# A state-space layer before a feed-forward layer: load and projection order, pack building, tap shifts and the C product rearranged

## What was changed

- x and W_in are loaded in another order; the first window's weight tiles 0 to 2 are projected before the statistics of the second window, tile 3 after them. The first window begins 16 positions later.
- The in-projection of tile 6 and of tiles 0 to 3 for the last window stand ahead of the packs. The packs are built in 14 steps, one after each eviction of the in-projection of tiles 4 to 15, in two buffers; a cast is issued one step after its product.
- The tap shifts are no DMA copies any more: eight matmuls with a 0/1 matrix for each half of 512 positions pick and add the taps on 16 partitions, ScalarE copies the sum, and the C product sums over 16 partitions.
- The 16 C products of the first half stand by fours after pack groups 2 to 5 of the last window, those of the second half by fours after out-projection tiles 1 to 4.
- In the out-projection the statistics matmuls come half a tile later, and the second pass of the norm beside it goes in steps of two tiles, not four.

```diff
-AW = [(0, 368), (368, 728), (728, 1088)]
+AW = [(16, 368), (368, 728), (728, 1088)]
+A0 = AW[0][0]
-SW = 1040
+SW = 1031
...
-    d_cw = nc.dram_tensor("c_w_rep", [128, 2048], F32, kind="ExternalInput").ap()
+    d_cw = nc.dram_tensor("c_w_t", [16, 2048], F32, kind="ExternalInput").ap()
+    d_eo = nc.dram_tensor("pick_tap", [128, 128], BF16, kind="ExternalInput").ap()
...
-    PKF = REG("PKF", O_S + 3712, 128, 1024, F32)
-    MASK = REG("MASK", O_S + 8192, 128, PAD, F32)
+    PKF = [REG("PKF0", O_S + 3712, 128, 1024, F32), REG("PKF1", O_TMP, 128, 1024, F32)]
...
     DR = REG("DR", O_TMP, 128, T, F32)
-    ACCB = [REG(f"ACCB{i}", O_TMP + 4352 + 704 * i, 128, 344, BF16) for i in range(2)]
-    ACCS = REG("ACCS", O_S, 128, SW, BF16)
+    ACCB = REG("ACCB", O_S, 128, SW, BF16)
+    SST = [REG("SST0", O_TMP + 4352, 16, 512, BF16), REG("SST1", O_S + 3488, 16, 512, BF16)]
...
     def ring_load(n):
+        dst = RT(n)[0:16, :] if n == N_CW else RT(n)
         ring_tok[n] = DMA("gpsimd", s_ring[n % R],
-                          lambda e, n=n: e.dma_start(out=RT(n), in_=ring_src[n]))
+                          lambda e, n=n, dst=dst: e.dma_start(out=dst, in_=ring_src[n]))
...
     x_load(0)
-    W("gpsimd", x_tok[(0, 1)])
-    for n in range(4):
+    W("gpsimd", x_tok[(0, 2)])
+    for n in range(3):
         ring_load(n)
-    W("sync", ring_tok[1])
+    W("sync", ring_tok[0])
     x_load(1)
-    W("gpsimd", x_tok[(1, 1)])
+    W("gpsimd", x_tok[(1, 2)])
+    ring_load(3)
+    W("sync", ring_tok[2])
+    x_load(2)
     for n in range(4, 7):
         ring_load(n)
-    W("sync", ring_tok[5])
-    x_load(2)
-    W("gpsimd", x_tok[(2, 1)])
+    W("gpsimd", x_tok[(2, 2)])
     ring_load(7)
...
-            V(lambda e: e.tensor_copy(out=xn3[:, :, 0:PAD], in_=xpad3))
+            V(lambda e: e.tensor_copy(out=xn3[:, :, A0:PAD], in_=xpad3[:, :, A0:PAD]))
             W("scalar", xp_tok)
-            A(lambda e: e.activation(out=xq3[:, :, 0:PAD], in_=xpad3, func=AF.Square))
+            A(lambda e: e.activation(out=xq3[:, :, A0:PAD], in_=xpad3[:, :, A0:PAD],
+                                     func=AF.Square))
...
-    def in_proj_t(t, ws, pool):
+    def in_proj_t(t, ws, pool, beside=iter(())):
...
@@ -406,56 +412,77 @@
                         XNj(j, a0, a1), j == 0, j == DT - 1, inc=(j == DT - 1))
                 if j == DT - 1:
                     xp_evict(t, w, bs[w], tp)
+                    next(beside, None)
         return tp
...
+    sig3 = SIGA.rearrange("p (j s) -> p j s", j=DT)
+    sig83 = SIG8.rearrange("p (j s) -> p j s", j=DT)
+    pkf4 = [p.rearrange("p (j o s) -> p j o s", j=8, o=NO) for p in PKF]
+    pk_cast = [None, None]
+
+    def build_packs(free_tok):
+
+        W("vector", sig_tok)
+        W("vector", free_tok)
+        lag = t0 = None
+
+        def cast(g, h, tok):
+            W("scalar", tok)
+            pk_cast[g % 2] = A(lambda e: e.copy(
+                out=PK[:, (g * DT + 8 * h) * 128:(g * DT + 8 * h + 8) * 128], in_=PKF[g % 2]))
+
+        for h in range(2):
+            W("vector", pk_cast[0])
+            W("vector", t0)
+            t0 = V(lambda e: e.memset(pkf4[0][:, :, 0, :], 1.0))
+            for o in range(1, NO):
+                W("vector", t0)
+                t0 = V(lambda e, o=o, h=h: e.tensor_mul(
+                    out=pkf4[0][:, :, o, :], in0=pkf4[0][:, :, o - 1, :],
+                    in1=sig3[:, 8 * h:8 * h + 8, :]))
+            for g in range(NG):
+                if g > 0:
+                    W("vector", t0)
+                    W("vector", pk_cast[g % 2])
+                    t0 = V(lambda e, h=h, g=g: e.tensor_mul(
+                        out=pkf4[g % 2], in0=pkf4[(g - 1) % 2],
+                        in1=sig83[:, 8 * h:8 * h + 8, :].unsqueeze(2).broadcast_to(
+                            (128, 8, NO, 16))))
+                if lag is not None:
+                    cast(*lag)
+                lag = (g, h, t0)
+                yield
+            cast(*lag)
+            lag = None
+            yield
+
+    P03, P07 = [0, 1, 2, 3], [0, 1, 2, 3, 6, 7]
     tp = ln1_stats(0)
     ln1_apply(0, tp)
-    P03, P07 = [0, 1, 2, 3], [0, 1, 2, 3, 6, 7]
-    in_proj_j([0, 1, 2, 3], 0, P03)
+    in_proj_j([0], 0, P03)
+    in_proj_t(1, [0], P03)
+    in_proj_t(2, [0], P03)
     tp = ln1_stats(1)
     ln1_apply(1, tp)
+    in_proj_t(3, [0], P03)
     in_proj_j([0, 1, 2, 3], 1, P03)
     in_proj_t(4, [0, 1], P03)
     in_proj_t(5, [0, 1], P03)
     tp = ln1_stats(2)
     xn_last = ln1_apply(2, tp)
-
-
...
-    for h in range(2):
-        W("vector", pk_cast)
...
-        for g in range(NG):
-            W("scalar", t0)
-            pk_cast = A(lambda e, g=g, h=h: e.copy(
-                out=PK[:, (g * DT + 8 * h) * 128:(g * DT + 8 * h + 8) * 128], in_=PKF))
-            if g < NG - 1:
-                W("vector", pk_cast)
-                t0 = V(lambda e, h=h: e.tensor_mul(
-                    out=pkf4, in0=pkf4,
-                    in1=sig83[:, 8 * h:8 * h + 8, :].unsqueeze(2).broadcast_to(
-                        (128, 8, NO, 16))))
-        if h == 0:
-            in_proj_t(6, [0, 1], P03)
-            tp = in_proj_j([0, 1, 2, 3], 2, P03)
-            for t in range(4):
-                ring_free(t, tp)
-    pk_tok = pk_cast
-    for t in range(4, 7):
-        ring_free(t, in_proj_t(t, [2], P07))
-    for t in range(7, DT):
-        ring_free(t, in_proj_t(t, [0, 1, 2], P07))
+    in_proj_t(6, [0, 1], P03)
+    tp = in_proj_j([0, 1, 2, 3], 2, P03)
+    for t in range(4):
+        ring_free(t, tp)
+    packs = build_packs(xn_last)
+    for t in range(4, DT):
+        ring_free(t, in_proj_t(t, [2] if t < 7 else [0, 1, 2], P07, packs))
+    for _ in packs:
+        pass
+    pk_tok = pk_cast[1]
...
-    sh_tok = {}
-    pack_tok = {}
     tg_free = [None, None]
-
-    def pack_groups(k, gs, acc_prev):
+    acc_tok = {}
+
+    def pack_groups(k):
+
         u0, u1 = UW[k]
         n = u1 - u0
-        last = acc_prev
-        for g in gs:
+        last = acc_tok.get(k - 1)
+        for g in range(NG):
             b = next_bank(P03)
...
-            pack_tok[(k, g)] = tp
...
             if g == 0:
                 last = tm
-                continue
-            W("vector", tm)
-            if g == NG - 1 and k == 2:
-                W("vector", sh_tok[0])
-            dst = ACCB[k % 2] if g == NG - 1 else ACC
-            tg_free[g % 2] = last = V(lambda e, dst=dst, g=g: e.tensor_add(
-                out=dst[:, 0:n], in0=ACC[:, 0:n], in1=TMPG[g % 2][:, 0:n]))
-        return last
-
-    def shift_taps(k, tok):
-
-        u0, u1 = UW[k]
-        n = u1 - u0
-        W("sync", tok)
+            else:
+                W("vector", tm)
+                dst = ACCB[:, u0 - 57:u1 - 57] if g == NG - 1 else ACC[:, 0:n]
+                tg_free[g % 2] = last = V(lambda e, dst=dst, g=g: e.tensor_add(
+                    out=dst, in0=ACC[:, 0:n], in1=TMPG[g % 2][:, 0:n]))
+            acc_tok[k] = last
+            yield
+        wx_free[k] = tp
+
+    wx_free = {}
+    ss_tok = {}
+
+    def state_sum(w):
+
+        b = (6, 7)[w]
+        W("tensor", bank_tok[b])
+        W("tensor", acc_tok[w + 1])
         for o in range(NO):
-            sh_tok[k] = DMA("sync", s_sh[k], lambda e, o=o: e.dma_start(
-                out=ACCS[16 * o:16 * o + 16, u0 - 57 + o:u1 - 57 + o],
-                in_=ACCB[k % 2][16 * o:16 * o + 16, 0:n]))
+            c0 = 7 + 512 * w - o
+            tp = mm(pb[b][0:16, 0:512], EO[:, o * 16:(o + 1) * 16], ACCB[:, c0:c0 + 512],
+                    o == 0, o == NO - 1, inc=(o == NO - 1))
+        W("scalar", tp)
+        bank_tok[b] = ss_tok[w] = A(lambda e: e.copy(out=SST[w], in_=pb[b][0:16, 0:512]))
...
     def c_proj(w, ts):
 
+        W("tensor", ss_tok[w])
         for t in ts:
             b = next_bank(P03)
             W("tensor", bank_tok[b])
-            tp = mm(pb[b][:, 0:512], RT(N_CW)[:, t * 128:(t + 1) * 128],
-                    ACCS[:, 7 + 512 * w:519 + 512 * w], True, True, inc=True)
+            tp = mm(pb[b][:, 0:512], RT(N_CW)[0:16, t * 128:(t + 1) * 128],
+                    SST[w], True, True, inc=True)
...
-    acc = None
     for k in range(2):
-        acc = pack_groups(k, range(NG), acc)
-        shift_taps(k, acc)
-    acc = pack_groups(2, range(3), acc)
+        for _ in pack_groups(k):
+            pass
+    tail_groups = pack_groups(2)
+    next(tail_groups)
+    state_sum(0)
+    next(tail_groups)
     W("tensor", ring_tok[N_CW])
-    W("tensor", sh_tok[0])
-    W("tensor", sh_tok[1])
-    W("vector", pack_tok[(2, 2)])
-    c_proj(0, range(DT))
-    shift_taps(2, pack_groups(2, range(3, NG), acc))
-    W("gpsimd", pack_tok[(2, NG - 1)])
+    t = 0
+    for _ in tail_groups:
+        c_proj(0, range(t, t + 4))
+        t += 4
     wx_tok = {}
-    for i in range(6):
-        wx_tok[i] = DMA("gpsimd", s_wx[i], lambda e, i=i: e.dma_start(
-            out=WX[:, i * 2048:(i + 1) * 2048], in_=d_wout[8 + i]))
...
```

(86 more changed lines are left out.)

## The computation

```python
def layer(x):                                   # x: (4, 2048, 2048)
    x = x + layernorm(attn(layernorm(x)))
    return x + layernorm(ffn(layernorm(x)))

def attn(x):                                    # EMBED 2048, STATE 16
    x_proj = x @ proj_in_w.T + proj_in_b
    delta = softplus(x_proj @ B_w.T)
    sigA = sigmoid(A)
    def step(h, inp):
        x_t, d_t = inp
        h = h * sigA + x_t[:, :, None] * d_t[:, None, :]
        y_t = h.sum(axis=1) @ C_w.T + D_param * x_t
        return h, y_t
    y = scan(step, zeros, (x_proj, delta))      # along the sequence
    return y @ proj_out_w.T + proj_out_b + x

def ffn(x):                                     # INTER 8192, int8 weights
    gate = silu((x @ w_gate) * s_gate)
    up = (x @ w_up) * s_up
    return ((gate * up) @ w_down) * s_down
```

## The kernel as it stood

| | |
|---|---|
| time, median of 3 runs | 1803.51 us (1802.57 to 1803.76) |
| the profiled execution's own time | 1803.88 us |
| its span, slowest core (all: 1793.7 to 1802.3) | 1802.3 us |
| TensorE matmuls busy | 1682.1 us, 93% |
| VectorE, ScalarE, GpSimd busy | 404.6, 256.9, 222.1 us |
| chain that ended last | PE 90%, DVE 3%, issue 2%, DMA 2%, ACT 2% |
| moved by DMA | 238.47 MB |

### One profiled run, no edit

One profiled execution on the slowest core, in us unless ns is written; L12 is line 12 of the kernel. 1 busy time (PEld: TensorE's weight loads), 2 busy tenths in 40 slices (PEclk: granted clock), 3 DMA queues, 4 the chain that ended last, 5 costly groups with the idle time before them and its releaser, 6 DMA issues.

```text
span 1802.3 us, 21036 instructions; the slowest of 8 cores (1793.7 to 1802.3 us)
## 1 busy us (share of the span) xinstructions
PE 1682.1 (93%) x7992; PEld 786.8 (44%) x7992; DVE 404.6 (22%) x736; ACT 256.9 (14%) x416; POOL 222.1 (12%) x422
## 2 busy tenths in 40 slices
PE   4849998998999999999999999999999999999991
PEld 2426653443444444444444444444444444444440
DVE  5341153284551110111010002511101110001005
ACT  2422200232220101010010002101010101101000
POOL 0000000000111111111111111111111111111100
PEclk8969998999999999999999999999999999999996
DMA  8408304122444444444444444744444444444422
GB/s 196 104 7 130 63 7 81 24 71 82 142 152 152 152 152 152 152 152 152 153 153 152 153 155 150 242 152 152 152 152 152 152 152 152 152 155 153 152 90 93
DMA packets 72610, 238.47 MB, mean 132 GB/s; under 512 B 7872, under 2 KB 14784, under 8 KB 72512
## 3 DMA queue, kind: packets, MB, share of 16 engines
q0 software_dynamic: 60192, 219.18, 38.4%
q1 hardware_dynamic: 11600, 17.57, 3.1%
q10 hardware_dynamic: 720, 0.36, 0.1%
HBM read 145.59 MB, written 8.39 MB: 85 GB/s over the span
## 4 chain that ended last, share of the span: by engine, by line
PE 90%; DVE 3%; issue 2%; DMA 2%; ACT 2%; SPq 0%; DVEq 0%; POOL 0%; ACTq 0%; POOLq 0%
PE pb L100 90%; DMA RING<-w_in_t 1%; DMA XT<-xT 1%; DVE PKF L445 1%; ACT PK L441 1%; DMA ACCS<-ACCB 0%; DVE XT L881 0%; SPq L547 0%; ACT XP L376 0%; DVE XP L562 0%; DVE T L874 0%; DVE XN L359 0%; DVE XN L645 0%; DVE T L878 0%; DVE PKF L436 0%
## 5 line engine op out<-in xcount | busy, mean ns | idle before, releaser
L100 PE MATMUL pb<-XN,RING 128*128 128x512 bf16 (+2 forms) x4864 | 1014.6, 371 | 38.6 <-ACT XP L376 26.8
L100 PEld LDWEIGHTS pb<-XN,RING 128*128 128x128 bf16 x4864 | 477.8, 98 | 572.7 <-issue 48.2
L100 PE MATMUL pb<-FUS,RING 128*128 128x512 bf16 x2048 | 442.4, 379 | 0.0
L100 PEld LDWEIGHTS pb<-FUS,RING 128*128 128x128 bf16 x2048 | 200.4, 98 | 241.6
L775 DVE SCALAR_TENSOR_TENSOR FUS<-pb,COLS,GS 128x512 bf16<-128x512 f32 x128 | 96.1, 751 | 715.4 <-PE pb L100 687.9
L228 POOL DMA_DIRECT2D RING<-wgu_t x256 | 135.7, 531 | 816.9 <-PE pb L100 801.7
L768 ACT ACTIVATE GS<-pb,COLS 128x512 f32<-128x512 f32 x128 | 88.2, 689 | 738.2 <-PE pb L100 709.2
L228 POOL DMA_DIRECT2D RING<-wd_t x128 | 67.8, 530 | 374.2 <-PE pb L100 368.3
L846 DVE TENSOR_TENSOR YS<-YS,XN 128x512 f32<-128x512 f32 x30 | 20.8, 692 | 371.0 <-ACT XN L831 371.0
L100 PE MATMUL pb<-XP,RING 128*128 128x512 bf16 (+2 forms) x368 | 83.4, 381 | 1.6 <-ACT VAR L663 1.5
L831 ACT ACTIVATE XN<-pb,COLS 128x512 bf16<-128x512 f32 x32 | 22.0, 688 | 402.2 <-PE pb L100 402.2
(11 more groups left out here) (70 smaller groups left out, 453.7 us busy)
## 6 DMA issues: line engine op xcount, KB each, us to landing
RING<-wgu_t POOLq DMA_DIRECT2D x256, 512.0 KB, 3.6
RING<-wd_t POOLq DMA_DIRECT2D x128, 512.0 KB, 3.6
RING<-w_in_t POOLq DMA_DIRECT2D x16, 512.0 KB, 12.2
out_xT<-XT SPq DMA_DIRECT2D x16, 512.0 KB, 3.3
XT<-xT SPq DMA_DIRECT2D x8, 720.0 KB, 11.0
RING<-w_out_t POOLq DMA_DIRECT2D x10, 512.0 KB, 5.1
WX<-w_out_t POOLq DMA_DIRECT2D x6, 512.0 KB, 15.6
XT<-xT SPq DMA_DIRECT2D x4, 608.0 KB, 13.7
```

Source lines behind the costliest of these rows:

```text
L100: e.matmul(o, l, r, start=st, stop=sp))
```

## On the chip

New time over old: 0.9782, so faster.

| | before | after |
|---|---|---|
| time, median | 1803.04 us | 1764.27 us (1762.9 to 1765.34) |
| ratio | | 0.9782, 95% interval 0.9768 to 0.9797 |
| span, slowest core | 1802.3 us | 1763.8 us |
| TensorE matmuls busy | 1682.1 us, 93% | 1670.3 us, 95% |

38.8 us faster, where 54 were forecast; the upper end of the range, 1763 us, was 1.3 us too low.

The account below looks back on a forecast made before the run. TensorE was taken to bound the kernel, with holes in the first 450 us. Packs 29, C phase 16, start 4 and norm about 5 us make 54 us: 1749.5 us, range 1740 to 1763.

Parts of the forecast that it names:

- the start: First window: TensorE waited for four weight tiles, now one suffices and VectorE's norm sets the pace; 4 us gained.
- the C products: C phase: 8.2 us copy wait gone, 15 us back from product blocks, against 3.5 and about 4 us; sum 16 us.
- the packs: In-projection: packs issued between later evictions, hidden by 72 us of projection, remove the 24.5 us wait and smaller stalls; 29 us.
- the norm: Beside the out-projection, where TensorE is busy 5.89 of 10 us and VectorE full: finer steps return about 5 us.
- loads that starve TensorE and halve its clock: New load order and six out-projection loads ahead of the next ring tile could give 1810 us; chance of slower 0.02.

## Afterwards

### Why the prediction was wrong

The direction and the main mechanism were right, two terms of the sum were too large. Forecast were 54 us (1749.5 us, at most 1763 us); measured were 38.8 us (1764.3 us). By stages of the slowest core's trace the start brought 5.5 us less than its term and the C products 11.3 us less; the packs and the norm together brought 1.2 us more.

**The packs: right, and the main cause of the gain.** Before, TensorE stood 24.5 us because ScalarE, which executes in order, had casts of 1.05 us ahead of the eviction that frees tile 6's banks, and each cast waited for a VectorE product of 1.24 us. The forecast was 29 us for issuing the packs between later evictions and projecting tile 6 first. The stage measured 26.4 us, or 28.3 without a tap sum of 1.9 us that the change put there. With the packs alone put back into one block the kernel took 1791.4 us, 27.1 us more, and the wait was 24.6 us again. That run had one buffer again too, so the 27.1 us belong to the place of the packs and their second buffer together.

**The norm: right.** Steps of two tiles instead of four were to return 5 us; 6.9 us came. TensorE's waits for the out-projection's evictions by VectorE, first 460 us before and first 450 us after (total, times, longest), show where from:

```profile
PE pb L100 <- DVE XN L645: 7.5, 4, 3.7
PE pb L101 <- DVE XN L675: 1.8, 6, 0.6
```

All of the 7.5 us lay beside the norm, and 0.8 of the 1.8 us do. No run has the finer steps alone; the statistics matmuls were also moved there.

**The start: the step that failed first.** The forecast was 4 us, since "now one suffices": only tile 0 has to be there for the first window. That holds on the trace: the second window's statistics ended at 49.7 instead of 54.1 us. But tile 3 is also used there, right behind them, and the new order issues its load only when most of the second window of x has landed, at 40.9 us, together with the third window from another queue. It took 15.7 us beside it, where the first weight tile had taken 7.8 us; TensorE waited 7.0 us, and the stage ended 1.5 us late. With tile 3 alone moved to the first three the wait was gone on every core, the rest came 5.1 us earlier, and the kernel took 1759.7 us: the stage then gives 3.6 us, close to the forecast 4. The error was to count what the first use needs and not to follow each load to its use. The Trainium skill, "DMA: Bandwidth & Descriptors", section "Queues, rings and completion order", says that each DMA engine takes turns between the queues that have work for it; the 15.7 us beside the third window agree with that.

**The C products: the step that was mis-sized.** 16 us were forecast, 17.9 with the tap sum counted in the stage before; 6.6 us came. Three things take up 10.2 of the missing 11.3 us, and 1.1 us stay unexplained:

- 5.0 us of slow clock. Two pack groups and an out-projection tile take 4.2, 4.1 and 5.1 us instead of 2.5, 2.5 and 3.6, at a granted clock that falls to the lower of its two levels, 1.2 GHz, in parts (0.50 between 238 and 240 us). With the products over 128 partitions instead of 16 the clock stayed at 1.00 with the same gaps of 0.9 us; with the gaps cut to 0.65 us it stayed there with 16. On all eight cores both had no slow group, and the stretch took 26.5 and 25.5 us instead of 31.4. The forecast counted the waits, but not that TensorE, with 16 of 128 partitions used in the products and a stop behind each four, would be clocked down.
- 3.5 us of waits in the second half. An out-projection tile with its two statistics matmuls and four products repeats every 5.70 us, while its 22 matmuls need 4.82 (at 49 in 10.74 us). Two stops of 0.26 and 0.28 us show in each repetition (lines below). With four banks in turn the next tile needs the bank of the first product, which VectorE frees only after the tile's own eviction. The forecast had this wait in the first half alone.
- 1.7 us more wait in the first half: a group and four products repeat every 4.65 us where the clock is full, and need 3.23; over four groups 5.7 us instead of 4.

```profile
255.27 1.89 PE L101 MATMUL pb<-XP,RING 128*128 128x512 bf16 x7 [0.28 <-DVE XP L594]
...
260.32 0.37 PE L101 MATMUL pb<-SST,RING 16*128 16x512 bf16 x1 [0.26 <-DVE XN L675]
260.98 1.89 PE L101 MATMUL pb<-XP,RING 128*128 128x512 bf16 x8 [0.28 <-DVE XP L594]
```

The Trainium skill, "TensorE: Matmul & The Clock Gate", section "A second HAM failure mode: psum-queue depth-cycling", says that short stops between groups of matmuls as banks are cycled can make the clock swing between its levels. The trace agrees for products over 16 partitions, where the clock fell with stops of 0.9 us and not with 0.65 us; with products over 128 partitions stops of 0.9 us did not bring it down.

With both edits, tile 3 first and 128 partitions, the kernel took 1754.0 us. What is left to 1749.5 us, 4.5 us, is of the size of the 5.2 us of bank waits in the second and third point; these were read from the trace, and no run without them was made.

What was to make the kernel slower, loads that starve TensorE and halve its clock, was seen in small at the start: TensorE waited 7.0 us for one tile, and the granted clock was 0.66 between 50 and 60 us. The 5.0 us of slow clock among the C products did not come from loads: between 230 and 240 us, where the clock was 0.69, the DMA engines were 1% busy.

### What to carry to other kernels

An in-order engine that evicts should get long work in pieces behind evictions, never as a block in front of one: here that, with a second buffer, was 27 of 39 us. When loads are put in another order, follow every load from its issue to its first use, with what shares the engines meanwhile; what the first matmul needs is not enough. When a small product is put between matmuls, count the banks for the whole cycle, and look at the granted clock afterwards: here a product that uses few partitions, together with short stops, cost 5.0 us in clock beside 5.7 us in waits.

### What the hardware showed beyond that

Stops of 0.9 us in 4.65 us with four 16-partition products in each brought the clock down on all eight cores, and again on all eight with the packs put back and with tile 3 moved forward. The same stops with 128 partitions did not, on eight cores and, with tile 3 first, on eight more, nor did stops of 0.65 us with 16. How much is lost varies: the stretch between the tap sums took 29.5 to 32.0 us on the 24 cores where the clock fell. In the second half, where four such products stand with 18 full matmuls and the stops that show are 0.26 and 0.28 us in 5.70 us, the clock stayed at 1.00 as well:

```profile
250.00:260.00 10.00, 9.41 (x41) 3.63 (x41) 3.95 (x6) 1.21 (x2) 0.00 (x0) 1.00 1.03 160
260.00:270.00 10.00, 8.87 (x39) 3.65 (x40) 6.19 (x10) 1.26 (x2) 0.00 (x0) 1.00 0.18 29
```

128 partitions do not keep the clock up under all conditions: in the kernel before, the products of the first half, over 128 partitions, followed each other every 0.66 us, with 0.22 us of columns in each, and the granted clock there was

```profile
252.00:254.00 2.00, 1.21 (x4) 0.30 (x3) 2.00 (x4) 0.00 (x0) 0.00 (x0) 0.79 0.00 0
254.00:256.00 2.00, 1.78 (x4) 0.31 (x3) 2.00 (x4) 0.00 (x0) 0.00 (x0) 0.50 0.00 0
```

The same load order cost the cores of one execution between 1.0 and 7.5 us of wait for tile 3, and the slowest core sets the time: the cores' spans went from 1755.0 to 1763.8 us, and with tile 3 first and 128 partitions only from 1749.7 to 1752.5 us.
